# Flamingo gated block, one core: groups of 8 heads by 4 batches, expert rests by adding DMAs, eight gated buffers

## The diff under test

The work goes in 8 groups of 8 heads by 4 batches each, that is two tiles of 128 rows, where a tile is 4 heads (32 rows) of 4 batches. The first unit moves from slot 28 to slot 20 and there are 84 slots. Every step of a group has a new slot. `x`, the context and the output are laid out by tiles on the host's side of the launch. The rests of the expert weights are no longer subtracted by VectorE and GpSimd: ScalarE writes minus the rounded weight into `we_lo`, and two DMAs of 1 MB each, issued by GpSimd, add `we_f` to it. The buffers of gated halves between ScalarE and GpSimd become 8 where they were 4. The context is held for all groups at once, and the output sums are a ring of 8 tiles.

```diff
-BG = 4
-G = B // BG
-UNITS = BG * E // 2
+QH = 4
+QS = QH * J
+TILES = B * S // P
+NT = 2
+G = TILES // NT
+HG = NT * QH
+HEADS = G * HG
+PER_TILE = E // 2
+UNITS = NT * PER_TILE
...
 LAG = 12
-SLOTS = H + LAG + G * UNITS
+FIRST_UNIT = HG + LAG
+SLOTS = FIRST_UNIT + G * UNITS
 KVS = 8
-GES = 4
+GES = 8
+RING = 8
...
-AT_MIX, AT_RESIDUAL, AT_ROOT1, AT_NORM1 = (4, -1), (4, -1), (5, -1), (6, -1)
-AT_XN, AT_ROUND, AT_REST = (9, -1), (9, -1), (8, -1)
...
+AT_MIX, AT_RESIDUAL, AT_ROOT1, AT_SCALES1, AT_NORM1 = (12,), ((12,), (12,)), (13,), (13,), (15,)
+AT_XN, AT_ROUND, AT_REST = (16,), (16,), (16,)
+AT_ROUTE, AT_TOP, AT_LOGISTIC, AT_ROUND_GATES, AT_GATES_T, AT_BIAS = (19,), (19,), (19,), (21,), (23,), (24,)
+POOL_GATES, POOL_GATES_REST, FIRST_GATES = (25,), (26,), 24
+AT_REDUCE, POOL_NINTH = ((5,), (8,)), ((7,), (10,))
+AT_TANH, AT_GAINS, WE_ROUND, WE_REST, OTHER_REST = 1, 3, 5, (15, 21), 17
...
 # GpSimd, in the loop over slots
-                    if n % 2 == 0:
-                        pool.wait_ge(we_hi_s, n + 1)
-                        pool.tensor_tensor(piece(we_lo, n), piece(we_f, n), piece(we_hi, n), ALU.subtract).then_inc(we_lo_s, 1)
+                if slot in WE_REST:
+
+                    k = WE_REST.index(slot)
+                    es_ = slice(E // 2 * k, E // 2 * (k + 1))
+                    pool.wait_ge(we_in[k][0], 16)
+                    pool.wait_ge(we_in[k][1], 16)
+                    pool.wait_ge(we_neg_s, WE_PARTS * (k + 1))
+                    pool.dma_start(we_lo[:, :, es_], we_f[:, :, es_], accum_op=ALU.add).then_inc(we_lo_s[k], 16)
...
 # ScalarE, in the loop over slots
-                if 0 <= slot - WE_ROUND < WCH:
-                    n = slot - WE_ROUND
-                    act.wait_ge(we_in[n // (WCH // LB)], 16)
-                    act.activation(piece(we_hi, n), piece(we_f, n), ACT.Copy).then_inc(we_hi_s, 1)
+                if 0 <= slot - WE_ROUND < LB * WE_PARTS:
+                    k, n = divmod(slot - WE_ROUND, LB)
+                    act.wait_ge(we_in[k // 2][n], 16)
+                    act.activation(experts(we_hi, n, k), experts(we_f, n, k), ACT.Copy).then_inc(we_hi_s, 1)
+                    act.activation(experts(we_lo, n, k), experts(we_f, n, k), ACT.Copy, scale=-1.0).then_inc(we_neg_s, 1)
...
 # TensorE, a unit
-                if g == 0 and u == 0:
-                    pe.wait_ge(we_lo_s, WCH // 2)
-                    pe.wait_ge(we_odd_s, WCH // 2)
                 k = UNITS * g + u
+                if k < PER_TILE:
+                    pe.wait_ge(we_hi_s, LB * (q + 1))
+                    pe.wait_ge(we_lo_s[q // 2], 16)
...
 # VectorE
-                if slot in range(WE_ODD, WE_ODD + WCH, 2):
-                    n = slot - WE_ODD + 1
-                    dve.wait_ge(we_hi_s, n + 1)
-                    dve.tensor_tensor(piece(we_lo, n), piece(we_f, n), piece(we_hi, n), ALU.subtract).then_inc(we_odd_s, 1)
```

More of the change, by code:

```diff
@@ L77 @@
[L77 to L89, removed]
+TAIL = HEADS - FIRST_UNIT + 1
+TAIL_BANKS = (1, 3, 4, 2, 0)
+WARM_UP, WARM_MORE = 16, 4
+WE_PARTS = E // 2
+AT_STATS, AT_ROOT, AT_SCALES, AT_NORM = ((-10, 1), (-10, 1)), (-10, 1), (-9, 1), (-8, 1)
@@ L92, in unit_at, with due, first_due, gates_at @@
+AT_TANH, AT_GAINS, WE_ROUND, WE_REST, OTHER_REST = 1, 3, 5, (15, 21), 17
+def due(slot, at):
+    if len(at) > 1 and slot == at[1]:
+        return (1,)
+    g, h = divmod(slot - at[0], HG)
+    return (g,) if h == 0 and 0 <= g < G and (g > 1 or len(at) == 1) else ()
+def first_due(slot, at, first):
+    return due(slot, at) + ((0,) if slot == first else ())
+def gates_at(slot, at, first):
+    return tuple(g for g in due(slot, at) if g > 0) + ((0,) if slot == first else ())
 def unit_at(slot):
-    k = slot - H - LAG
+    k = slot - FIRST_UNIT
@@ L120, with scale_count, turn_of, turn_count @@
 V, MIX, XN = "v", "mix", "xn"
-TURNS = [(V, 0)]
+TURNS = [(V, 0, t) for t in range(NT)]
 for _slot in range(SLOTS):
     for _kind, _at in ((MIX, AT_MIX), (XN, AT_XN), (V, AT_V)):
[L124 to L134, removed]
+        TURNS += [(_kind, _g, 0) for _g in due(_slot, _at)]
+def scale_count(g, t):
+    return NT + g if g else t + 1
+def turn_of(kind, g, t):
+    return TURNS.index((kind, g, t if (kind, g) == (V, 0) else 0))
+def turn_count(kind, g, t=0):
+    return turn_of(kind, g, t) + 1
 def build(nc, x, bias, ctxt_in, g_xattn, g_ffn, toep_in, wr, we, be, out):
@@ L180, in build @@
[L180 to L193, removed]
@@ L206, in build @@
[L206 to L211, removed]
+        mv = sb("mv", [P, TILES, 2])
+        sd = sb("sd", [P, TILES])
+        rstd = sb("rstd", [P, TILES])
+        shift = sb("shift", [P, TILES])
+        v_sb = sb("v_sb", [P, NT, L])
@@ new lines, in build @@
+        vbT = sb("vbT", [P, NT, LB, BG, QS])
+        w_sb = sb("w_sb", [P, NT * NB * QH, J])
+        u_sb = sb("u_sb", [P, 2, NT, NB, QH])
+        vT = sb("vT", [P, 2, NT, LB, BG, QS])
+        cT = sb("cT", [P, G, NT, LB, BG, QS])
+        kv = sb("kv", [P, KVS, NB, J, J])
+        z_sb = sb("z_sb", [P, 2, QH, NB, J, J + 1])
+        mixT = sb("mixT", [P, 2, NT, NB, QH, J])
+        x1 = sb("x1", [P, 2, NT, L])
+        stats1 = sb("stats1", [P, NT, 6])
+        mv1 = sb("mv1", [P, NT, 2])
@@ new lines, in build @@
+        sd1 = sb("sd1", [P, NT])
+        rstd1 = sb("rstd1", [P, NT])
+        shift1 = sb("shift1", [P, NT])
+        xn = sb("xn", [P, NT, L])
+        xnT_hi = sb("xnT_hi", [P, 2, NT, LB, P], F32R)
+        xnT_lo = sb("xnT_lo", [P, 2, NT, LB, P], F32R)
+        logits_hi = sb("logits_hi", [P, NT, E])
+        logits = sb("logits", [P, NT, E])
+        top8 = sb("top8", [P, NT, 8])
+        idx8 = sb("idx8", [P, NT, 8], U32)
+        diff = sb("diff", [P, NT])
+        tdiff = sb("tdiff", [P, NT])
@@ L212, in build @@
+        wts = sb("wts", [P, NT, TOP])
+        hit = sb("hit", [P, NT * TOP, E])
+        gk = sb("gk", [P, NT, TOP, E])
+        gate = sb("gate", [P, 2, NT, E])
+        gate_parts = sb("gate_parts", [P, PARTS, NT, E])
+        gate_r = sb("gate_r", [P, NT, E], F32R)
+        gateT = sb("gateT", [PARTS * NT * E, P], F32R)
+        acc, acc2 = we_f[:, 0], we_f[:, 1]
         ge = sb("ge", [P, GES, F])
-        Y = [bank(f"Y{n}", [P, LB * BG, PAIR]) for n in range(Y_BANKS)]
+        Y = [bank(f"Y{n}", [P, NB, PAIR]) for n in range(Y_BANKS)]
@@ L216, in build @@
         M = [bank(f"M{n}", [P, 2, F]) for n in range(UNIT_BANKS)]
[L217 to L222, removed]
+        T = [bank(f"T{n}", [P, NT * LB, P]) for n in range(2)]
+        R = bank("R", [P, NT * F])
+        x_tile_in = [sem(f"x_tile_loaded{t}") for t in range(NT)]
+        x_in = [sem(f"x_loaded{n}") for n in range(G // 2)]
@@ L261, in after, with wait_v, wait_vT, biased_count @@
                 eng.wait_ge(s, n)
[L263 to L270, removed]
-            else:
-                eng.wait_ge(v_s, BG * g + BH * (c + 1) - (BH if g else 0))
-        def wait_vT(eng, g, c):
-            if g == 0 and c == 0:
+        def wait_v(eng, g, t):
+            if (g, t) == (0, 0):
+                eng.wait_ge(v_first_s, 1)
+            else:
+                eng.wait_ge(v_s, NT * g + 1)
+        def wait_vT(eng, g, t):
+            if (g, t) == (0, 0):
                 eng.wait_ge(vT_first_s, 1)
             else:
-                eng.wait_ge(vT_s, HALF * g + c)
+                eng.wait_ge(vT_s, g + 1)
+        def biased_count(g, t):
+            return NT + g if g else t + 1
+        def turn_bank(kind, g, t=0):
+            return T[turn_of(kind, g, t) % 2]
         def pairs(eng, g, h):
+            t, q = divmod(h, QH)
             if h < 2:
                 wait_vT(eng, g, 0)
+                eng.wait_ge(cT_in[g], 16)
+            if g == 0 and h == QH:
                 wait_vT(eng, g, 1)
[L286 to L291, removed]
+            after(eng, y_s, HG * g + h - KVS + 1)
+            s = slice(J * q, J * (q + 1))
+            vi = vT[:, g % 2, t, :, :, s].rearrange("p n b i -> p (n b) i").unsqueeze(2).broadcast_to([P, NB, J, J])
+            cj = cT[:, g, t, :, :, s].rearrange("p n b i -> p (n b) i").unsqueeze(3).broadcast_to([P, NB, J, J])
+            return eng.tensor_tensor(kv[:, (HG * g + h) % KVS], vi, cj, ALU.mult)
         def unit_psum(k):
@@ L323, in _ @@
+            for t in range(NT):
+                sp.dma_start(x_sb[:, t:t + 1], x[:, t:t + 1]).then_inc(x_tile_in[t], 16)
             load_ctxT(0)
-            load_toep(0)
+            load_toep(0, 0, 2)
+            sp.dma_start(bias_row[:], bias.partition_broadcast(P)).then_inc(bias_in, 16)
+            load_x(0, NT, 2 * NT)
+            load_toep(1, 2, 4)
             sp.dma_start(g_raw[:, 0:1], g_xattn.partition_broadcast(P)).then_inc(g_in, 16)
             sp.dma_start(g_raw[:, 1:2], g_ffn.partition_broadcast(P)).then_inc(g_in, 16)
-            sp.dma_start(bias_row[:], bias.partition_broadcast(P)).then_inc(g_in, 16)
+            load_ctxT(1)
@@ L328, in _ @@
+            load_toep(2, 4, 8)
```

(182 more changed lines are left out.)

478 lines of the change are left out of this document (221 added, 257 removed).

## The program it belongs to

```python
# x1 = x + tanh(g_xattn) * mix(layernorm(x)),  v = layernorm(x), x1r = x2r = ctx, 16 groups ("heads") of 8 rows
kv  = vr[:, :, :, None, :] * x2r[:, :, None, :, :]      # 8 x 8 row pairs of a head, each 256 long
y   = causal_conv(kv, k[head]) + kv * skip              # written with an FFT of 512
out = einsum('bhijl,bhil->bhjl', y, x1r)
# out = x1 + tanh(g_ffn) * ffn(layernorm(x1)), top 2 of 8 experts
logits = einsum('bsd,de->bse', x, Wr); w = softmax(top_k(logits, 2)); gate = w scattered over 8 experts
out = sum_e gate[..., e] * (x @ We[e] + be[e])          # We: 8 x 256 x 256
```

## The kernel as it stood

| | |
|---|---|
| median of 3 runs | 227.71 us |
| the profiled execution: its time, its span | 226.6 us, 224.6 us |
| busy over the span: PE, DVE, ACT, POOL | 201.6 (90%), 158.0 (70%), 91.5 (41%), 153.9 (69%) us |
| chain that ended last: PE, DVE, POOL, issue, ACT, DMA | 56%, 18%, 10%, 9%, 4%, 2% |
| granted TensorE clock | 1.00 in all windows |
| `kv` product on POOL, mean, count | 1096 ns, 63 |
| `mixT` reduction on DVE, mean, count | 2544 ns, 16 |
| `we_lo` subtractions: POOL (L449), DVE (L928) | 4 x 1381 ns, 4 x 950 ns |

### One profiled run, no edit

One profiled execution on the slowest core, in us unless ns is written; L12 is line 12 of the kernel. 1 busy time (PEld: TensorE's weight loads), 2 busy tenths in 40 slices (PEclk: granted clock), 3 DMA queues, 4 the chain that ended last, 5 costly groups with the idle time before them and its releaser, 6 DMA issues.

```text
span 224.6 us, 2881 instructions
## 1 busy us (share of the span) xinstructions
PE 201.6 (90%) x844; PEld 143.9 (64%) x844; DVE 158.0 (70%) x309; ACT 91.5 (41%) x216; POOL 153.9 (69%) x185
## 2 busy tenths in 40 slices
PE   6788996794798899978999999989999899999994
PEld 6644662361475677745786776757876588788882
DVE  2757999989969784793868684796757837453334
ACT  3583695001932268036532222333531335744320
POOL 2197999999918699908819899929541555646860
PEclk9999999999999999999999999999999999999999
DMA  6899100200000004000000000000000000000001
GB/s 171 326 398 371 73 0 6 93 0 1 0 3 0 0 0 117 23 0 3 25 0 0 23 3 26 23 0 0 26 0 23 1 26 23 23 0 23 26 23 47
DMA packets 7166, 10.83 MB, mean 48 GB/s; under 512 B 1168, under 2 KB 5488, under 8 KB 7152
## 3 DMA queue, kind: packets, MB, share of 16 engines
q1 hardware_dynamic: 7152, 10.66, 14.0%
HBM read 8.56 MB, written 2.10 MB: 47 GB/s over the span
## 4 chain that ended last, share of the span: by engine, by line
PE 56%; DVE 18%; POOL 10%; issue 9%; ACT 4%; DMA 2%; DVEq 0%; SPq 0%; POOLq 0%; ACTq 0%
PE Y L660 13%; PE M L679 8%; PE M L681 8%; PE M L680 8%; PE Y L661 6%; POOL kv L291 5%; DVE mixT L798 5%; PE T L642 3%; POOL w_sb L377 3%; DVE z_sb L789 2%; PE R L704 2%; PE Y L679 2%; PE Y L680 2%; PE Y L681 2%; DVE stats L811 2%
## 5 line engine op out<-in xcount | busy, mean ns | idle before, releaser
L291 POOL TENSOR_TENSOR kv<-vT,cT 128x512 f32<-128x512 f32 x63 | 67.7, 1096 | 18.4 <-ACT vT L500 18.3
L660 PE MATMUL Y<-kv,toep 128*128 128x512 f32 x128 | 66.3, 599 | 10.0 <-DVE z_sb L789 4.9
L425 POOL TENSOR_TENSOR we_f<-we_f,ge 128x256 f32<-128x256 f32 x60 | 44.0, 734 | 33.8 <-issue 15.3
L789 DVE TENSOR_TENSOR z_sb<-Y,cT 128x512 f32<-128x512 f32 x64 | 42.9, 684 | 23.4 <-PE Y L661 23.4
L679 PE MATMUL M<-we_hi,xnT_hi 128*128 128x512 f32 x98 | 43.2, 441 | 3.9 <-DVE we_f L876 2.3
L661 PEld LDWEIGHTS Y<-kv,toep 128*128 128x128 f32 x128 | 24.2, 189 | 30.7 <-issue 30.7
L798 DVE TENSOR_REDUCE mixT<-z_sb 128x256 f32<-128x2304 f32 x16 | 40.7, 2544 | 1.1 <-PE T L642 0.8
L681 PE MATMUL M<-we_hi,xnT_lo 128*128 128x512 f32 x98 | 38.5, 393 | 0.0
L680 PE MATMUL M<-we_lo,xnT_hi 128*128 128x512 f32 x98 | 38.4, 392 | 0.0
L661 PE MATMUL Y<-kv,toep 128*128 128x256 f32 x128 | 38.0, 379 | 0.0
L660 PEld LDWEIGHTS Y<-kv,toep 128*128 128x128 f32 x128 | 23.0, 189 | 17.3 <-POOL kv L291 8.5
(11 more groups left out here) (94 smaller groups left out, 264.0 us busy)
## 6 DMA issues: line engine op xcount, KB each, us to landing
cT<-in_ctxt SPq DMA_DIRECT2D x4, 512.0 KB, 4.4
toep<-in_toep SPq DMA_DIRECT2D x4, 512.0 KB, 7.1
we_f<-in_we SPq DMA_DIRECT2D x2, 1024.0 KB, 12.7
out<-we_f SPq DMA_DIRECT2D x16, 128.0 KB, 1.7
x_sb<-in_x SPq DMA_DIRECT2D x3, 512.0 KB, 8.6
x_sb<-in_x SPq DMA_DIRECT2D x2, 256.0 KB, 3.6
be_f<-in_be SPq DMA_DIRECT2D x12, 8.0 KB
bias_row<-in_bias SPq DMA_DIRECT2D x1, 64.0 KB, 5.2
```

The source lines that it names most:

```text
L291: return eng.tensor_tensor(kv[:, h % KVS], vi, cj, ALU.mult)
L425: pool.tensor_tensor(acc2[:, g % 2, b], acc2[:, g % 2, b], ge[:, n % GES], ALU.add).then_inc(sum_s, 1)
L660: pe.matmul(y, toep[:, h, 0:P], m, start=True, stop=False)
L789: dve.tensor_tensor(z_sb[:, q % 2, h % QH, :, :, 0:J], Y[(H * g + h) % Y_BANKS][:].rearrange("p n (j i) -> p n j i", i=J), ci.broadcast_to ...
```

## On the chip

Change in run time: -4.2%.

The kernel after takes 218.76 us in the median of 4 runs (215.51 to 219.25), the kernel before on the same chip 227.22 us (225.88 to 227.73). The ratio is 0.9576 with a 95% interval of 0.947 to 0.9681. Its profiled execution took 215.51 us, with a span of 213.7 us against 224.6 us before.

A forecast was written before the change was run, and what follows sets the result against it. VectorE and GpSimd were taken to bound the first stage, TensorE the other two. First unit 18 us earlier, 12 us given back, 6 us left, plus 2 us for smaller groups: 227.7 - 8 gives 219.5 us; 8 in 10 between 212.5 and 225.5.

The forecast's parts named there:

- the weight rests: First stage: four rests of 1.38 us on GpSimd and four of 0.95 us on VectorE go, leaving 1.83 us a slot.
- the eight slots fewer: First stage, 28 to 20 slots: 6 us are left, the time heads of eight slots waited for both vector engines.
- the smaller groups: Normalisation: groups of half the size block VectorE for shorter stretches, for which 2 us were added.
- Twenty slots take 37 us, and the first unit starts near 48.5 us: First stage: at 1.83 us a slot, 20 slots take 37 us; first unit near 48.5 us, 18 us earlier.
- Eight slots that become head and unit give back 12 us: Later stages: eight slots with a unit alone now hold head and unit, 8 x (3.1 - 1.6) = 12 us given back.
- ScalarE has room for eight more roundings: ScalarE: takes 8 more roundings, but was busy only 16.6 of the 36 us.
- The strongest way to the other side: Near slot 20: late DMAs or delayed GpSimd stall TensorE, 8 us eaten up, 231 us; slower by over 0.5% had chance 0.10.

## Review

### Why the prediction was right, and which of its terms were mis-sized

The time of 218.76 us lies beside the forecast of 219.5 us (227.7 - 8 is 219.7), and the direction has the cause that was forecast: TensorE waits less, while its work does not shrink. In the profiled executions its idle time fell from 14.2 to 6.8 us ahead of the first unit and from 5.6 us to nothing behind it, 12.9 us in all, and its busy time grew by 2.0 us; that is the 10.9 us between the spans. What brought the two falls is shown only in part.

- *Ahead of the first unit, the weight rests.* With the adding DMAs alone, the kernel before took 225.19 us for 227.91 us, and this idle time fell by 1.9 us. With the eight subtractions put back alone, the kernel after took 219.68 us in its fastest execution for 215.51 us, 4.2 us more (5.2 us by the medians). Why the rests are worth more in the kernel after was not separated.
- *Ahead of the first unit, the eight slots fewer.* The forecast counted 6 us of heads that wait for the two vector engines there. With the first unit put back from slot 20 to slot 28 alone, the kernel after took 221.94 us, 3.2 us more by the medians and 3.5 us by the fastest executions, with intervals that overlap. In the one trace of that run 3.2 us of the 3.6 us longer span are a single wait, 4.60 us for 1.35 us, behind a slow small product on VectorE, and not in the added slots. So the 6 us of this term are not shown.
- *Behind the first unit, the smaller groups.* The forecast gave them 2 us, for shorter stretches in which VectorE is blocked; the idle time that went away here is 5.6 us. With the adding DMAs alone 5.7 us of it stayed. With four buffers in place of eight, with the subtractions put back or with the first unit at slot 28 it stayed away. So it goes with what is left of the change, the groups of half the size with their new slots, layout and ring of output sums; which of these was not separated.

Step by step, the sum did this:

- *Twenty slots take 37 us, and the first unit starts near 48.5 us.* Twenty slots took 38.3 us. The first unit started at 46.47 us, since the first convolution came at 8.15 us in place of 11.02 us. This earlier start was not in the sum (11.0 and 37 are 48.0). The timeline shows where it comes from: `x` arrives in a tile of 128 KB, its statistics start at 2.92 us in place of 3.72 us, and VectorE applies them itself at 4.39 us, where ScalarE did it from 7.23 us on before. A slow first convolution gives a part back: the second one starts 1.9 us earlier and not 2.9 us. No run tested this term by itself.
- *Eight slots that become head and unit give back 12 us, and the smaller groups bring 2 us.* From the first unit to the last matmul it was 154.6 us before and 164.0 us after, 9.4 us for the forecast 10. Inside it the sizes were larger both ways: the 5.6 us of idle time went away, while TensorE's work there grew by 15.0 us, of which eight convolutions of 1.29 us are 10.3 us; the rest was not broken down.
- *ScalarE has room for eight more roundings.* By the share of busy time it had. In the order of its queue it had not: in a run with the small product of the normalisation (the shift, minus the mean times the reciprocal deviation) moved from VectorE to ScalarE, four roundings of 2.1 us in all stood ahead of the third group's rows, and TensorE stood idle for 3.35 us until these came.
- *The strongest way to the other side, that the adding DMAs land late or the small steps delay the first units.* It didn't happen. The first DMA was issued at 29.56 us and took 10.2 us to land, against the first unit at 46.47 us; the second was issued at 40.69 us and took 8.0 us, against the unit that needs its half at 51.74 us, some 3 us later.

One term was missing. The profiled execution took 215.51 us and the median 218.76 us, so some 3 us are given back in most executions. The shift, a product of 128x2 elements on VectorE, takes 0.16 us beside an idle GpSimd and took 0.92 us in the profiled execution, where GpSimd was at work. In three variants it took much longer, until GpSimd's row of work ended: 2.73 us with the first unit at slot 28, 2.83 us with transposes that nobody reads put into TensorE's idle time, and 6.50 us with the subtractions put back. TensorE then stood idle for 4.6 to 7 us, and the granted clock fell to 0.50. With this product moved to ScalarE none of four executions was over 218 us and the median was 216.53 us. That is in accord with the product as the cause of the long executions and does not prove it, since none of the kernel after's own long ones was traced.

That the forecast came so near to the median is in part luck: the profiled execution gained 10.8 us for the 8 us of the sum, and most executions lose some 3 us against the profiled one, which the sum did not have either. A smaller difference of this kind is in the kernel before, whose executions took 226.2 to 226.4 us at a mean clock of 1.000 and 227.7 to 227.9 us at 0.992.

### What to carry to other kernels

Split the span into stages and count in each the idle time of the engine that does most of the work; where other engines pace a stage, work taken off exactly these comes out at the end. When a part of a change is put back to learn its price, look in the trace where the lost time lies before it is called the price of that part: here most of it lay in a wait that comes and goes in other variants too. Where a gain removes slack, look through the order of each queue, not only at its busy share, for the step that the next group now waits for. One profile of a kernel whose order of work can fall either way shows only one of its courses.

### What the runs showed of the hardware that was not expected

- A VectorE product of two small operands, both in the state buffer, waits for GpSimd's products (lines below: the kernel before with GpSimd idle, then two of the kernel after). The Trainium skill ("SBUF — State Buffer", section "SBUF: two separate sides") says that VectorE with two such inputs and GpSimd take a shared pair of ports as an exclusive lock for a whole instruction. The trace agrees with the exclusion: the 0.92 us end at 24.02 us, and GpSimd's row of five, 1.03 us each, has a border near 23.97 us. Three runs go beyond one instruction: there VectorE came in only when GpSimd had no further product to start, after 2.73, 2.83 and 6.50 us.

```profile
7.55 0.16 DVE L763 SCALAR_TENSOR_TENSOR shift<-mv,rstd 128x2 f32<-128x2 f32 x1
...
23.10 0.92 DVE L785 SCALAR_TENSOR_TENSOR shift<-mv,rstd 128x2 f32<-128x2 f32 x1
...
21.90 5.17 POOL L315 TENSOR_TENSOR kv<-vT,cT 128x512 f32<-128x512 f32 x5
```

- TensorE's granted clock fell from 1.00 to 0.50, that is from 2.4 to 1.2 GHz, in or behind idle stretches of 2.56 us and of 4.59 us, and was back at 1.00 some 3.5 and 5.5 us after work began again. Behind a stretch of 1.35 us in the kernel after it stayed at 1.00, and behind one of 1.89 us in the run with the first unit at slot 28. The length of the stretch alone does not tell: in the kernel before with the adding DMAs alone, a stretch of 1.88 us that ends at 8.37 us was followed by 0.50 from 10 to 12 us. A convolution that otherwise takes 1.29 us of the stream took 2.5 us meanwhile (38.59 to 41.08 us in the kernel after).
- A DMA that adds 1 MB of float32 from the state buffer to the state buffer took 10.2 and 8.0 us from issue to landing in the kernel after, and 1.2 to 1.3 us of GpSimd's time to issue; in the kernel before with the DMAs alone it was 6.9 to 7.0 us and 0.8 to 0.9 us.
